# VectorE's turn rotated, and the second attention block without values, in a 16-image hybrid kernel on one core

## The chip, the cores and the metric

The kernel runs on one core of a Trainium2 chip. The metric is device time in microseconds (us) of one execution; for a kernel it is the median of several executions. TensorE (PE) multiplies matrices into PSUM, VectorE (DVE) and ScalarE (ACT) work on vectors, GpSimd (POOL) takes powers and issues scattered DMAs here, and SyncE (SP) issues the plain loads. The engines run their own programs and wait for each other on semaphores.

## The reference

For 16 images of 128 channels and 32 x 32 positions (1024 tokens of 128 numbers each), three blocks follow each other, each with a residual:

```
x = x + linear_attention(group_norm(x))                      # block A: elu+1 features, 8 heads
t = tokens(x)
t = t + block_B(layer_norm(t))                               # block B: see below
t = t + experts(layer_norm(t))                               # block C: top 2 of 8 experts

block_B(u):  q, k, v = split(u @ W_qkv + b_qkv)              # q, k minus their own mean
             q2 = normalise(q*q / sum(q*q))                  # over channels
             k2 = k*k / sum(k*k);  k2 = k2 / norm over tokens
             kv = k2^T v                                     # 128 x 128
             out = (v + q2 @ kv / sqrt(N)) @ W_out + b_out
```

## The kernel before, in words

The blocks run as a software pipeline over the 16 images. One pass of the pipeline is called a turn. In turn i an engine works on several images at once: `im[0]` is image i, `im[1]` image i-1, and so on, each in a later step. Each engine has its own `turn_body`, a fixed list of steps; the order within an engine is that list and nothing else. Turns 0 to 5 are written out, turns 6 to 15 are a hardware loop of two turns per pass (5 passes, so each engine takes a branch back 4 times), and the last turns are written out again. After them the 135 expert tiles follow ("the expert part"), which begin when TensorE has got through the last image's block B.

Steps that matter here, by engine, in the order of the turn. They bear the block's letter.

- TensorE: `a_attend(1)`, `a_group_mean`, `a_group_var`, `b_key_value(1)`, `c_transpose(0)`, `b_query_turned`, `a_query`, `b_kv_sums`, `c_transpose(1)`, `b_key_norm`, `a_key_value(0)`, `b_kv_out`, `c_router`, `b_output`, `b_transpose(0)`, `a_key_value(1)`, `b_transpose(1)`, `c_ranks`, `b_query`, `a_kv_sums`, `a_attend(0)`, `b_key_value(0)`. Keys and values of four token tiles at a time are made by `b_key_value(half)`: per pair of tiles one bias matmul and two matmuls of 256 columns (128 for the keys, 128 for the values). `b_kv_sums` sums the 8 tiles' values times keys, `b_kv_out` multiplies by `W_out`, and `b_output` (2 bias matmuls, 16 of 128 columns) makes the block's result.
- ScalarE: `b_query_norm`, `b_key_value(0)` (4 squares with their sums, 1 copy of the values), `c_normalise` (8 instructions; it makes the tiles that `c_transpose` on TensorE turns), `b_key_value(1)`, `c_weight_exp`, `c_transpose(0)`, `b_key_fourth`, `a_query`, `c_transpose(1)`, `b_kv_out`, `b_query_turned`, `a_key_value(0)`, `b_norm`, ...
- VectorE: `c_weights`, `b_kv_out` (it writes `KVO`, which `b_output` on TensorE needs: line 1226), `b_norm_shift`, `a_key_value(0)`, `c_router`, `b_output` (it adds the block's result to the tokens: line 1230), `c_norm`, `a_key_value(1)` (line 1132, needed by `a_kv_sums` on TensorE), `a_stats`, `a_kv_sums` (1139), ..., `b_query_scale`, `a_normalise`, `b_key_scale` (1191 to 1195), `b_key_norm` (1201), `b_norm` (1166 to 1180), `a_query` (1126). Ahead of turn 16 come 5 small instructions of the expert table, and behind it `early_tiles` (lines 1382 to 1402), the rest of that table; both are in `before` and `after` of VectorE's program.
- GpSimd: per turn 16 scattered DMAs, the roots and inverse roots that VectorE's norms need.

Lines 444 and 447 are the helpers of TensorE's matmuls and transposes, line 756 that of ScalarE's activations, line 1553 GpSimd's power.

Of the kernel before, what the change touches and what calls it, by code (L numbers as in the profile page):

```python
# [27 lines left out]
P = 128  # L28
# [22 lines left out]
ARENA = 17408  # L51
# [23 lines left out]
def build(nc, x, xt, consts, weights, w1, w2, b2, tid, out):  # L75
    with ExitStack() as ctx:
# [23 lines left out]
        wkc = sb("wkc", [3 * P])  # L100
        wvo = sb("wvo", [P])

        q_bias3, kv_bias3, out_bias3 = (sb(f"{k}_bias3", [HALF * P], BF16) for k in ("q", "kv", "out"))
# [34 lines left out]
        U, UT, Q2, Q2C = (cut(POS) for _ in range(4))  # L138
        split = [U[:, 0:4 * P], U[:, 4 * P:8 * P], UT[:, 0:4 * P]]
# [3 lines left out]
        KVT = cut(P + 2)  # L143
# [76 lines left out]
        def apart(eng):  # L220
# [17 lines left out]
        ut_psum, ut_ready, bq_psum, q2_ready, q4_ready, bkv_psum, bkv_sb = (  # L238
            sem(n) for n in "ut_psum ut_ready bq_psum q2_ready q4_ready bkv_psum bkv_sb".split())
        k2_inv, k2n, k4, k4_sums, qs_rt, q_scaled, qt_psum, qt_sb = (  # L240
            sem(n) for n in "k2_inv k2n k4 k4_sums qs_rt q_scaled qt_psum qt_sb".split())
        kvt_psum, kn_psum, kvt_sb, kn_rt, kvo_psum, kn_inv = (
            sem(n) for n in "kvt_psum kn_psum kvt_sb kn_rt kvo_psum kn_inv".split())
# [198 lines left out]
        def _(pe):  # L442
# [67 lines left out]
            def b_transpose(half):  # L510
                def step(n, h, p):
                    pe.wait_ge(u_ready, n + 1)
                    if some(2 * n + half):
                        pe.wait_ge(ut_ready, 2 * n + half)
                    for j in range(HALF):
                        t = half * HALF + j
                        last = turn(PU[:, j * P:(j + 1) * P], U[:, t * P:(t + 1) * P])
                    last.then_inc(ut_psum, 1)
# [17 lines left out]
            def b_key_value(half):  # L536
                def step(n, h, p):
                    if half:
                        pe.wait_ge(bkv_sb, 2 * n + 1)
                    else:  # L540
                        pe.wait_ge(q2_ready, n + 1)
                    for j in range(HALF):
                        t = half * HALF + j
                        if j % 2 == 0:
                            bias(PB[:, j * 2 * P:(j + 2) * 2 * P], kv_bias3)
                        last = mm(PB[:, j * 2 * P:(j + 1) * 2 * P], UT[:, t * P:(t + 1) * P], wkc[:, P:3 * P],
                                  start=False, stop=(j % 2 == 1))
                    last.then_inc(bkv_psum, 1)
                return step

            def b_query_turned(n, h, p):
                pe.wait_ge(q_scaled, n + 1)
                pe.wait_ge(bkv_sb, 2 * n + 2)
# [4 lines left out]
            def b_kv_sums(n, h, p):  # L558
                pe.wait_ge(k2n, n + 1)
                pe.wait_ge(bkv_sb, 2 * n + 2)  # L560
                if some(n):
                    pe.wait_ge(kvo_ready, n)
                for t in range(TILES):
                    last = mm(PSB[:, 0:P], KV[:, t, P:2 * P], K2N[:, t, :], start=(t == 0), stop=(t == TILES - 1))
                last.then_inc(kvt_psum, 1)

            def b_key_norm(n, h, p):
                pe.wait_ge(k4_sums, n + 1)
                if some(n):
                    pe.wait_ge(kvt_sb, n)  # L570
                mm(PSB[:, P:P + 1], k4s, ones[:, 0:1]).then_inc(kn_psum, 1)
# [44 lines left out]
            def turn_body(im):  # L616
# [6 lines left out]
                if im[2]:  # L623
                    b_key_value(1)(*im[2])
# [10 lines left out]
                if im[2]:  # L635
                    b_key_norm(*im[2])
                if im[0]:
# [21 lines left out]
                if im[1]:  # L659
                    b_key_value(0)(*im[1])  # L660
# [60 lines left out]
            b_key_value(1)(*last_image)  # L721
# [4 lines left out]
            b_key_norm(*last_image)  # L726
            b_kv_out(*last_image)
# [26 lines left out]
        def _(act):  # L754
# [30 lines left out]
            def b_norm(n, h, p):  # L785
# [3 lines left out]
                if some(n):  # L789
                    act.wait_ge(q4_ready, n)  # L790
                apart(act)
                for t in range(TILES):
                    last = act_of(U[:, t * P:(t + 1) * P], t_tile(n, t), ACT.Identity, bias=nmB[:, t:t + 1],
# [22 lines left out]
            def b_query_norm(n, h, p):  # L816
                act.wait_ge(q2_ready, n + 1)
                act.wait_ge(ut_psum, 2 * n + 2)
# [886 lines left out]
```

## Time and profile before

| what | value |
|---|---|
| median of 3 runs | 1200.84 us (1194.58 to 1203.2) |
| the profiled execution's own time | 1193.47 us |
| span of its instructions | 1191.6 us |
| busy share of the span | PE 88%, DVE 54%, ACT 61%, POOL 56% |
| mean granted TensorE clock | 0.942 |

The profiled execution is a little faster than the fastest of the three timed runs. All times inside the span count from its first instruction. The image turns take the span up to about 650 us, the expert part the rest.

### The profile page before, as it was taken

The numbers are of one execution on the slowest core, as the hardware profiler recorded it, in microseconds if no ns is written. First come the engines' busy times: TensorE is split into PE (matmuls) and PEld (weight loads), VectorE is DVE, ScalarE is ACT, GpSimd is POOL, SyncE is SP. The second block draws the span as 40 slices with busy tenths as digits, with TensorE's granted clock in tenths as the row PEclk, the third lists the DMA queues.
The fourth block names the chain that finished last, engine by engine and source line by source line (L and its number), as shares of the span: only waits on it lengthen the run. The fifth ranks groups of instructions, "written<-read, shape, count | busy, mean of one in ns | idle before, by whom it ended". The sixth has DMA issues, their size and how long they took to land.

```text
span 1191.6 us, 26858 instructions
## 1 busy us (share of the span) xinstructions
PE 1045.0 (88%) x6730; PEld 909.1 (76%) x6731; DVE 648.8 (54%) x2561; ACT 723.8 (61%) x2142; POOL 663.5 (56%) x612
## 2 busy tenths in 40 slices
PE   4778988898988989888858989999999999999990
PEld 2656777776767767676646979999999999999990
DVE  5336877876768777778765542222222222227765
ACT  1256776776667666676735645555555555558883
POOL 0002276666766667666756656666665555555551
PEclk9789998998889998899978999999999999999996
DMA  7101021120221202210121212322222222256756
GB/s 291 36 1 36 36 73 64 62 69 26 72 70 56 67 29 66 72 41 28 37 60 37 66 58 85 117 81 81 81 81 74 72 72 72 72 168 223 277 196 228
DMA packets 50460, 102.22 MB, mean 86 GB/s; under 512 B 12460, under 2 KB 30902, under 8 KB 50128
## 3 DMA queue, kind: packets, MB, share of 16 engines
q1 hardware_dynamic: 31104, 58.93, 15.7%
q0 software_dynamic: 16832, 34.12, 8.3%
q10 hardware_dynamic: 2448, 8.39, 1.7%
q14 instruction: 57, 0.47, 0.1%
q8 instruction: 19, 0.31, 0.1%
HBM read 57.70 MB, written 44.60 MB: 86 GB/s over the span
## 4 chain that ended last, share of the span: by engine, by line
PE 72%; DVE 11%; issue 5%; ACT 5%; DVEq 1%; DMA 0%; POOLq 0%; POOL 0%; ACTq 0%; SPq 0%
PE psum L444 68%; ACT arena L756 5%; PE psum L447 4%; DVE arena L1166 2%; DVE arena L1195 2%; DVE arena L1126 1%; DVE arena L1171 1%; DVE arena L1526 1%; DVE arena L1226 0%; DVE arena L1517 0%; DVE arena L1139 0%; DMA arena<-y_dram 0%; DVE arena L1193 0%; DVEq L1166 0%; ACT xn L756 0%
## 5 line engine op out<-in xcount | busy, mean ns | idle before, releaser
L756 ACT ACTIVATE arena<-psum 128x128 f32<-128x128 f32 (+4 forms) x647 | 272.9, 455 | 359.3 <-PE psum L447 254.1
L444 PE MATMUL psum<-arena 128*128 128x256 f32 (+3 forms) x2104 | 422.9, 341 | 18.1 <-DVE arena L1140 8.4
L444 PEld LDWEIGHTS psum<-arena 128*128 128x128 f32 x2104 | 344.8, 201 | 52.2 <-issue 13.7
L1635 POOL DMA_INDIRECT y_dram<-arena x270 | 271.7, 1006 | 199.1 <-issue 112.7
L1592 POOL DMA_INDIRECT slots_dram<-xn,pos x256 | 257.9, 1007 | 78.6 <-issue 78.6
L444 PEld LDWEIGHTS psum<-w_all,arena 128*128 128x128 f32 x2160 | 262.1, 192 | 7.3 <-issue 0.4
L444 PE MATMUL psum<-w_all,arena 128*128 x2160 | 262.9, 275 | 0.0
L756 ACT ACTIVATE arena<-psum,arena 128x256 f32<-128x256 f32 x540 | 235.3, 474 | 13.5 <-PE psum L444 9.3
L1475 DVE TENSOR_TENSOR arena<-psum,b_all 128x256 f32<-128x256 f32 x135 | 57.3, 425 | 254.6 <-PE psum L444 253.2
L1553 POOL TENSOR_TENSOR arena<-arena,m_half 128x1 f32<-128x1 f32 (+2 forms) x48 | 97.0, 2020 | 142.4 <-DVE arena L1114 100.4
L444 PE MATMUL psum<-wkc,arena 128*128 128x256 f32 (+1 forms) x512 | 112.3, 353 | 0.0
L447 PE MATMUL psum<-cst,arena 128*128 128x128 f32 x526 | 89.0, 276 | 23.2 <-ACT arena L756 23.2
L444 PE MATMUL psum<-wts,arena 128*128 128x256 f32 (+2 forms) x544 | 100.3, 331 | 9.0 <-ACT arena L756 9.0
L444 PEld LDWEIGHTS psum<-wts,arena 128*128 128x128 f32 x544 | 85.1, 199 | 20.3 <-ACT arena L756 13.1
L444 PEld LDWEIGHTS psum<-wkc,arena 128*128 128x128 f32 x512 | 75.8, 193 | 26.2 <-issue 22.5
L1467 DVE COPY arena<-w_all 128x512 f32 x135 | 57.8, 428 | 68.3 <-PE psum L444 32.2
L447 PEld LDWEIGHTS psum<-cst,arena 128*128 128x128 f32 x526 | 64.0, 143 | 29.7 <-issue 16.6
L1553 POOL TENSOR_TENSOR arena<-arena,p_half 128x8 f32<-128x8 f32 (+1 forms) x32 | 36.6, 1144 | 84.1 <-ACT arena L756 83.8
L444 PE MATMUL psum<-wvo,arena 128*128 128x128 f32 x256 | 68.3, 358 | 0.0
L756 ACT ACTIVATE arena<-arena 128x128 f32<-128x128 f32 x144 | 54.6, 380 | 20.3 <-DVE arena L1195 19.1
L756 ACT ACTIVATE arena<-t_all,arena 128x128 f32 (+1 forms) x128 | 50.9, 481 | 21.3 <-DVE arena L1186 21.3
L444 PEld LDWEIGHTS psum<-wvo,arena 128*128 128x128 f32 x256 | 52.4, 254 | 10.8 <-issue 10.8
(167 smaller groups left out, 1001.4 us busy)
## 6 DMA issues: line engine op xcount, KB each, us to landing
arena<-slots_dram SPq DMA_DIRECT2D x135, 132.0 KB, 2.1
arena<-y_dram SPq DMA_DIRECT2D x30, 512.0 KB, 4.4
arena<-in_x SPq DMA_DIRECT2D x16, 512.0 KB, 4.2
t_all<-in_xt SPq DMA_DIRECT2D x16, 512.0 KB
out_dram<-arena ACTq DMA_DIRECT2D x15, 512.0 KB, 4.0
y_dram<-arena POOLq DMA_INDIRECT x270, 2.3
w_all<-in_w SPq DMA_DIRECT2D x2, 2048.0 KB, 13.5
slots_dram<-xn,pos POOLq DMA_INDIRECT x256
```

The source lines that it names most:

```text
L444: return nc.tensor.matmul(o, lhsT, rhs, start=start, stop=stop)
L447: return nc.tensor.transpose(o, ap, C["ident"])
L756: return nc.scalar.activation(o, i, f, **kw)
L1126: v.scalar_tensor_tensor(QF, QF, 1.0, QR, ALU.min, ALU.add).then_inc(q_feat, 1)
L1166: last = v.bn_stats(bs[:, t, :], t_tile(n, t))
L1171: last = v.bn_aggr(mv[:, t, :], bs[:, t, :])
L1195: v.tensor_tensor(K2N, K2, bc(rk, P, 2), ALU.mult).then_inc(k2n, 1)
L1467: v.tensor_copy(W1C[p], w1_all[:, ds(e, 1), :].rearrange("p o h -> p (o h)"))
L1475: v.tensor_tensor(YS[q], tiles(PY[y_bank(t, q)], SUB), b2_all[:, ds(e, 1), :].broadcast_to([P, SUB, P]), ALU.add).then_inc(y_ready, 1)
L1553: return g.tensor_tensor(o, i, e[:, 0:i.shape[1]], ALU.pow)
L1592: g.indirect_dma_start(slots_dram, bass.IndirectOffsetOnAxis(ap=pos[k][p][:, t:t + 1], axis=0), XN[k][p][:, t, :], None).then_inc(xs_done[ ...
L1635: g.indirect_dma_start(y_dram, bass.IndirectOffsetOnAxis(ap=XS[q][:, j, P:P + 1].bitcast(U32), axis=0), YS[q][:, j, :], None, bounds_check ...
```

## The change

In block B the values are no longer made. Since v = u W_v + b_v, the sum of k2 times v over tokens equals (sum of k2 times u) W_v plus (sum of k2) b_v, and W_v W_out was in the kernel already as the folded map `wvo`. So:

- `b_key_value(0)` and `b_key_value(1)` become one `b_key` (2 bias matmuls, 8 of 128 columns), with one wait and one handing over; ScalarE's squares are 8 in a row and the 2 copies of values are gone.
- `b_kv_sums` multiplies the keys with the normalised tokens `U` (and a column of ones) in place of the values; its result `S2` is copied by ScalarE, turned by TensorE (`b_sums_turned`), copied by ScalarE again, and `b_kv_out` multiplies by `wvo`.
- On VectorE `b_kv_out` gets one more instruction (`KB`, the bias part), its last one takes two inputs, and a small copy `b_key_root` for the keys' norm stands between the two parts of `b_norm`.
- VectorE's list is rotated: the turn now begins with `b_output` (line 1230 before) and ends with `b_kv_out`, `b_norm_shift`, `a_key_value(0)`, `c_router`, `c_weights`; `c_weights` goes from ahead of `b_kv_out` to the end.
- `U` gets its own two spare columns, so the squares of the queries go to another buffer.

```
@@ TensorE
-            def b_key_value(half):
...
+            def b_key(n, h, p):
+                pe.wait_ge(q2_ready, n + 1)
+                for j in range(2):
+                    bias(PB[:, j * 512:(j + 1) * 512], k_bias3)
+                    for t in range(j * HALF, (j + 1) * HALF):
+                        last = mm(PB[:, t * P:(t + 1) * P], UT[:, t * P:(t + 1) * P], wkc[:, P:2 * P], start=False,
+                                  stop=(t % HALF == HALF - 1))
+                last.then_inc(bk_psum, 1)
...
-                    last = mm(PSB[:, 0:P], KV[:, t, P:2 * P], K2N[:, t, :], start=(t == 0), stop=(t == TILES - 1))
-                last.then_inc(kvt_psum, 1)
+                    last = mm(PSB[:, 0:P + 1], K2N[:, t, :], U[:, t, 0:P + 1], start=(t == 0), stop=(t == TILES - 1))
+                last.then_inc(s2_psum, 1)
...
+            def b_sums_turned(n, h, p):
+                pe.wait_ge(s2_sb, n + 1)
+                turn(PSB[:, 0:P], S2[:, 0:P]).then_inc(s2t_psum, 1)
...
-                pe.wait_ge(kvt_sb, n + 1)
-                mm(PSB[:, 0:P], KVT[:, 0:P], W["wout"]).then_inc(kvo_psum, 1)
+                pe.wait_ge(s2t_sb, n + 1)
+                mm(PSB[:, 0:P], S2T, wvo[:, :]).then_inc(kvo_psum, 1)
@@ ScalarE
+            def b_key(n, h, p):
+                act.wait_ge(bk_psum, n + 1)
...
+                for t in range(TILES):
+                    last = act_of(K2[:, t, :], PB[:, t * P:(t + 1) * P], ACT.Square, accum_out=k2s[:, t:t + 1])
+                last.then_inc(bk_sb, 1)
...
+                act_of(S2[:, 0:P + 1], PSB[:, 0:P + 1], ACT.Copy).then_inc(s2_sb, 1)
...
+                act_of(S2T, PSB[:, 0:P], ACT.Copy).then_inc(s2t_sb, 1)
@@ VectorE
+            def b_key_root(n, h, p):
+                dv.wait_ge(kn_psum, n + 1)
...
+                v.tensor_copy(kn, PU[:, 0:1]).then_inc(kn_sb, 1)
...
+                dv.wait_ge(s2_sb, n + 1)
+                v.tensor_scalar(KB, bvo[:, :], S2[:, P:P + 1], nri, ALU.mult, ALU.mult).then_inc(kn_inv, 1)
...
-                v.tensor_scalar(KVO, PSB[:, 0:P], nri, None, ALU.mult).then_inc(kvo_ready, 1)
+                v.scalar_tensor_tensor(KVO, PSB[:, 0:P], nri, KB, ALU.mult, ALU.add).then_inc(kvo_ready, 1)
@@ VectorE, turn_body
-                if im[5]:
-                    c_weights(*im[5])
-                if im[3]:
-                    b_kv_out(*im[3])
-                if im[2]:
-                    b_norm_shift(*im[2])
-                if im[1]:
-                    a_key_value(0)(*im[1])
-                if im[4]:
-                    c_router(*im[4])
                 if im[3]:
                     b_output(*im[3])
...
                 if im[1]:
+                    b_norm_stats(*im[1])
+                if im[2]:
+                    b_key_root(*im[2])
+                if im[1]:
                     b_norm(*im[1])
                 if im[0]:
                     a_query(*im[0])
+                if im[2]:
+                    b_kv_out(*im[2])
+                if im[1]:
+                    b_norm_shift(*im[1])
+                if im[0]:
+                    a_key_value(0)(*im[0])
+                if im[3]:
+                    c_router(*im[3])
+                if im[4]:
+                    c_weights(*im[4])
```

How it moves instructions shows at three places. The first is ScalarE in turn 5, from the squares of the queries' squares (`128x128 x8` from arena) on; `xn_1<-t_all` is `c_normalise`, `128x4x128` a copy of values. Before:

```order
L756 ACTIVATE arena<-arena 128x128 x8
L756 ACTIVATE arena<-psum 128x128 x4
L756 ACTIVATE arena<-psum 128x4x128
L756 ACTIVATE xn_1<-t_all,arena 128x128 x8
L756 ACTIVATE arena<-psum 128x128 x4
L756 ACTIVATE arena<-psum 128x4x128
L756 ACTIVATE ex<-dl 128x8
L756 ACTIVATE arena<-psum 128x512
L756 ACTIVATE arena<-arena 128x1024
```

The same stretch of ScalarE after the change:

```order
L761 ACTIVATE arena<-arena 128x128 x8
L761 ACTIVATE arena<-psum 128x128 x8
L761 ACTIVATE xn_1<-t_all,arena 128x128 x8
L761 ACTIVATE ex<-dl 128x8
L761 ACTIVATE arena<-psum 128x512
L761 ACTIVATE arena<-arena 128x1024
L761 ACTIVATE arena<-psum 128x1024 x2
L761 ACTIVATE arena<-psum 128x129
```

All eight squares of the keys now stand ahead of `c_normalise`, where four and a copy stood, and nothing of the keys stands behind it. The second place is VectorE at the head of the hardware loop, where the branch back lands. Before:

```order
L1180 TENSOR_SCALAR arena<-arena 128x8
L1126 SCALAR_TENSOR_TENSOR arena<-arena 128x1024
L287 UNCONDITIONAL_BRANCH
L287 ISA
L1320 TENSOR_SCALAR e<-ex 128x8
```

And VectorE there after the change; the last two rows belong to the adding of the block's result (line 1257 now), lines 1347 to 1351 are `c_weights`:

```order
L1316 TENSOR_TENSOR arena<-cst,arena 128x64 x2
L1322 TENSOR_TENSOR ohs<-arena 128x64
L1347 TENSOR_SCALAR e<-ex 128x8
L1349 RECIPROCAL wt<-e 128x8
L1351 TENSOR_TENSOR wt<-ex,wt 128x8
L293 UNCONDITIONAL_BRANCH
L293 ISA
L1257 ISA
L1257 TENSOR_TENSOR t_all<-t_all,psum 128x1024
```

The loop's head has moved from ahead of `c_weights` and `KVO` to behind `KVO`, `c_router` and `c_weights`. The third place is VectorE behind turn 16, at the end of the expert table. Before, `KVO` of image 14 (line 1226) follows the table:

```order
L1402 TENSOR_TENSOR avail<-start 128x8
L1320 TENSOR_SCALAR e<-ex 128x8
L1322 RECIPROCAL wt<-e 128x8
L1324 TENSOR_TENSOR wt<-ex,wt 128x8
L1219 TENSOR_SCALAR arena<-arena 128x1
L1221 RECIPROCAL arena<-arena 128x1
L1226 TENSOR_SCALAR arena<-psum,arena 128x128
```

After the change VectorE has `c_weights` of that turn and then the table; the adding (line 1257) follows the table's last row:

```order
L1347 TENSOR_SCALAR e<-ex 128x8
L1349 RECIPROCAL wt<-e 128x8
L1351 TENSOR_TENSOR wt<-ex,wt 128x8
L1413 TENSOR_TENSOR upto<-fits,cst 128x64
L1414 TENSOR_REDUCE cum<-upto 128x8
L1421 TENSOR_TENSOR arena<-cst,cum 128x704
```

Image 14's `KVO`, which stood behind the table, now stands ahead of it, and the adding of image 14's result now stands behind it.

## Rows read from the trace of the kernel before

**Rows 1.** The page: TensorE's busy time, share, instructions; then TensorE's granted clock by slices.
```profile
PE 1045.0 (88%) x6730; PEld 909.1 (76%) x6731; DVE 648.8 (54%) x2561; ACT 723.8 (61%) x2142; POOL 663.5 (56%) x612
...
PEclk9789998998889998899978999999999999999996
```
**Rows 2.** Chain that ended last (start, us): TensorE's `b_output`, first of 34 records.
```profile
164.51 6.24 PE psum L444 x34
...
199.66 7.56 PE psum L444 x34
...
236.08 6.24 PE psum L444 x34
...
273.25 6.68 PE psum L444 x34
...
529.90 6.28 PE psum L444 x34
...
565.85 4.65 PE psum L444 x34
```
**Rows 3.** Windows of 2 us: busy of PE, PEld, DVE, ACT, POOL, PEclk, DMA.
```profile
166.00:168.00 2.00, 2.00 (x12) 2.00 (x10) 1.71 (x25) 2.00 (x6) 1.47 (x2) 0.50 0.22 76
```
**Rows 4.** Timeline of TensorE, one turn (start, us, what, count, idle before and releaser).
```profile
139.19 0.37 PE L444 MATMUL psum<-q_bias,onesb 3*128 3x512 bf16 x1 [0.51 <-issue]
...
141.89 1.95 PE L444 MATMUL psum<-arena 128*128 128x129 f32 x16
...
145.49 0.39 PE L444 MATMUL psum<-kv_bias,onesb 3*128 3x512 bf16 x1
...
148.15 1.09 PE L444 MATMUL psum<-arena 128*128 128x136 f32 x8
...
150.24 0.38 PE L444 MATMUL psum<-kv_bias,onesb 3*128 3x512 bf16 x1
...
153.08 0.66 PE L447 MATMUL psum<-cst,xn 128*128 128x128 f32 x4
154.88 1.06 PE L447 MATMUL psum<-cst,arena 128*128 128x128 f32 x8 [1.14 <-ACT arena L756]
...
164.51 0.37 PE L444 MATMUL psum<-out_bias,onesb 3*128 3x512 bf16 x1 [0.76 <-DVE arena L1226]
```
**Rows 5.** Timeline of ScalarE in the same turn.
```profile
148.35 0.28 ACT L756 ACTIVATE arena<-psum 128x128 f32<-128x128 f32 x1 [1.61 <-PE psum L444]
...
149.37 0.61 ACT L756 ACTIVATE arena<-psum 128x512 f32<-128x512 f32 x1
149.84 3.19 ACT L756 ACTIVATE xn<-t_all,arena 128x128 f32<-128x128 f32 x8
```
**Rows 6.** Timeline of VectorE in the same turn.
```profile
136.10 1.21 DVE L1230 TENSOR_TENSOR t_all<-t_all,psum 128x1024 f32<-128x1024 f32 x1
...
140.83 0.68 DVE L1132 SCALAR_TENSOR_TENSOR arena<-arena 128x512 f32<-128x512 f32 x1
...
149.39 0.16 DVE L1107 COPY arena<-psum 128x2 f32<-128x2 f32 x1 [1.18 <-PE psum L444]
...
154.77 0.17 DVE L1191 TENSOR_SCALAR arena<-arena 128x8 f32<-128x8 f32 x1 [0.32 <-ACT arena L756]
...
157.56 1.96 DVE L1201 TENSOR_REDUCE arena<-arena 128x128 f32<-128x1024 f32 x1 [1.12 <-ACT arena L756]
...
163.11 0.17 DVE L1320 TENSOR_SCALAR e<-ex 128x8 f32<-128x8 f32 x1
...
163.63 0.15 DVE L1219 TENSOR_SCALAR arena<-arena 128x1 f32<-128x1 f32 x1
...
164.01 0.35 DVE L1226 TENSOR_SCALAR arena<-psum,arena 128x128 f32<-128x128 f32 x1
```
**Rows 7.** Timelines of VectorE and of TensorE where the loop branches back.
```profile
271.59 0.17 DVE L1320 TENSOR_SCALAR e<-ex 128x8 f32<-128x8 f32 x1 [1.96 <-issue]
...
273.25 0.58 PE L444 MATMUL psum<-out_bias,onesb 3*128 3x512 bf16 x1 [3.07 <-DVE arena L1226]
```
**Rows 8.** Timelines of VectorE and of TensorE behind turn 16.
```profile
596.40 0.22 DVE L1382 TENSOR_TENSOR upto<-fits,cst 128x64 f32<-128x64 f32 x1
...
605.22 0.35 DVE L1226 TENSOR_SCALAR arena<-psum,arena 128x128 f32<-128x128 f32 x1
...
605.71 0.58 PE L444 MATMUL psum<-out_bias,onesb 3*128 3x512 bf16 x1 [8.74 <-DVE arena L1226]
...
615.91 0.37 PE L444 MATMUL psum<-q_bias,onesb 3*128 3x512 bf16 x1 [0.51 <-issue]
```

More of the change, by code:

```diff
@@ L50 @@
 ROW = 132
-ARENA = 17408
+ARENA = 17600
 PAD_DEST = 4 * TOKENS
@@ L516, in step @@
                         t = half * HALF + j
-                        last = turn(PU[:, j * P:(j + 1) * P], U[:, t * P:(t + 1) * P])
+                        last = turn(PU[:, j * P:(j + 1) * P], U[:, t, 0:P])
                     last.then_inc(ut_psum, 1)
@@ L534, in b_query @@
                 last.then_inc(bq_psum, 1)
-            def b_key_value(half):
[L537 to L549, printed above, removed]
+            def b_key(n, h, p):
[6 more added lines that the diff above has]
+                last.then_inc(bk_psum, 1)
             def b_query_turned(n, h, p):
                 pe.wait_ge(q_scaled, n + 1)
-                pe.wait_ge(bkv_sb, 2 * n + 2)
+                pe.wait_ge(bk_sb, n + 1)
                 for t in range(TILES):
@@ L659, in turn_body @@
                 if im[1]:
-                    b_key_value(0)(*im[1])
+                    b_key(*im[1])
             def before(i):
@@ L1086, in second_block @@
                     v.tensor_copy(out_bias3[:, j * P:(j + 1) * P], first[:, 3 * P:4 * P])
-                for j in range(2):
-                    last = v.tensor_copy(kv_bias3[:, j * 2 * P:(j + 1) * 2 * P], first[:, P:3 * P])
+                for j in range(HALF):
+                    last = v.tensor_copy(k_bias3[:, j * P:(j + 1) * P], first[:, P:2 * P])
+                last = v.memset(U[:, :, P:P + 2], 1.0)
                 chain(last)
@@ L1173, in norm_stats, with b_norm_stats @@
                 dv.wait_ge(have_mv, n + 1)
-            def b_norm(n, h, p):
-                dv.wait_ge(t_l0, 2 * n + 2)
-                norm_stats(n, bsB, mvB, lnb_bs, lnb_mv)
+            def b_norm_stats(n, h, p):
+                dv.wait_ge(t_l0, 2 * n + 2)
+                apart(dv)
+                for t in range(TILES):
+                    last = v.bn_stats(bsB[:, t, :], t_tile(n, t))
+                last.then_inc(lnb_bs, 1)
+            def b_norm(n, h, p):
+                dv.wait_ge(lnb_bs, n + 1)
+                apart(dv)
+                for t in range(TILES):
+                    last = v.bn_aggr(mvB[:, t, :], bsB[:, t, :])
+                last.then_inc(lnb_mv, 1)
+                dv.wait_ge(lnb_mv, n + 1)
                 if some(n):
@@ L1483, in _ @@
             before_last, last_image = image(IMAGES - 2), image(IMAGES - 1)
-            c_weights(*image(IMAGES - 3))
-            b_kv_out(*last_image)
-            c_router(*before_last)
             dv.wait_ge(w1_scaled, 1)
```

111 lines of the change are left out of this document (57 added, 54 removed).

## The prediction

> **What bounds the kernel now.** I read the page first, then the chain that ended last, then the timelines of one turn. The page shows TensorE busy 88% of the span with 0.942 of its clock [rows 1]. The expert part behind 650 us is TensorE alone at full clock, and the change does not touch it; what it can give or cost must come from the image turns. There the chain gives a turn's length as the distance from one `b_output` on TensorE to the next, and shows a second thing: the same 34 records of `b_output` take 4.65 us at 565.85 but 6.2 us or more in the eleven turns from 164.51 to 529.90 [rows 2] (six of the twelve rows stand there, the first and the last of the eleven among them). The difference is the clock: a window inside such a stretch has 0.50, that is 1.2 instead of 2.4 GHz [rows 3]. Those eleven rows sum to 75.3 us; less 11 x 4.65 that is 24.1 us of half clock, all on the path, since TensorE goes straight on from `b_output` to the transposes and queries of the next image.
>
> Taking that off, a turn has a floor: (199.66 - 164.51) - 1.59 = 33.56 and (236.08 - 199.66) - 2.91 = 33.51 us. The next one, (273.25 - 236.08) - 1.59 = 35.58, is 2.0 longer; in it VectorE sits 1.96 us at the loop's branch back, straight ahead of `c_weights` and `KVO`, and TensorE waits 3.07 us for `KVO` [rows 7]. So the 401.3 us from 164.51 to 565.85 are 11 x 33.5 + 24.1 + 4 branches x 1.95, and 0.9 more (the first five instructions of the expert table ahead of turn 16's `KVO`).
>
> What sets the floor is not TensorE. In the turn of [rows 4 to 6] TensorE waits 0.76 us ahead of `b_output` for `KVO`, and VectorE runs from 149.39 to 164.36 with two waits, 0.32 and 1.12 us, both for ScalarE's work on the keys. That chain (VectorE's attention, query and key scaling, the fourth powers, the key norm, the next image's statistics, `KVO`) is the bound; TensorE is the bound only from `b_output` to `a_attend`.
>
> **Keys in one piece.** On TensorE `b_key_value` took 145.49 to 148.15 and 150.24 to 153.08, 2.66 and 2.84 us [rows 4]. The new `b_key` has the form of `b_query`, 139.19 to 141.89, 2.70 us. So 2.8 us of TensorE's work go in each turn; one transpose of 0.1 to 0.4 us comes. But in the turn's order the freed time lies just ahead of `c_transpose(0)`, and that waits for ScalarE's `c_normalise`. ScalarE now does 8 squares ahead of it: four took 148.35 to 149.37, so eight end at 150.4, then 3.19 us of `c_normalise` to 153.6 [rows 5]. TensorE's 2.84 us of work become a wait of 3.4 us, and `c_transpose(0)` starts at about 153.65 where it started at 153.08. Behind it `b_query_turned` no longer waits its 1.14 us: 154.1 for 154.88. VectorE's 0.32 us at line 1191 goes, so the keys' scaling ends about 0.3 us sooner. That is all that the 2.8 us are worth at full clock.
>
> **The clock.** From the end of `a_attend(1)` at 149.2 to 153.65 TensorE has now only the two tiny group matmuls, 4.4 us almost without work. In the trace the clock fell to half ahead of or in `b_output` in eleven turns, each time behind a stretch of `b_kv_out`, the small `c_router` matmuls and a wait of 0.8 to 3 us; the 1.14 us wait amid transposes at 154.88 was never followed by half clock. The new stretch is longer and emptier than all of those except the branch turns, so I expect half clock from somewhere in 151 to 155, for about as long as it lasted at `b_output`, 3 to 6 us (twice the 1.59 and 2.91 us lost there). TensorE's work there (turned queries, `a_query`, `b_kv_sums`) then runs 1.5 to 3.2 us late, 2.3 in the middle. Of this about 1.5 us is covered: the key norm was ready at 159.7 and is now needed at about 161.2, behind VectorE's statistics. So the delay of a turn is 0 to 1.7 us; I take 0.8. In return TensorE now comes late to `c_router` and goes on without a pause into `b_output`, so that this runs at full clock. The Trainium skill, page "TensorE: Matmul & The Clock Gate", section "Why this matters for your kernels", says to avoid idle gaps between bursts of matmuls because the clock goes back to half behind them. It speaks against a step that empties TensorE where it waits anyhow, and its full price is in the fourth case below.
>
> **VectorE's own work.** `c_weights` takes 163.11 to 163.63, 0.52 us, ahead of `KVO` [rows 6], and leaves. `KB` and the small copy `b_key_root` come: the nearest rows are 0.15 us (line 1219, 128x1) and 0.35 us (line 1226, 128x128 from PSUM), so 0.3 to 0.7 together; I take 0.4. The `KVO` with two inputs I take at 0.35 as before; it cannot be below 0.15, and twice as long would cost 0.35. `c_weights` now stands between `c_router` and the adding at 136.10, which had no wait at full clock; line 1132 behind it ends at 141.5 and `a_kv_sums` begins at 141.89 behind `b_query` [rows 4, 6], so 0.4 of its 0.5 us are covered and 0.1 to 0.2 shows. With the 0.3 of the keys the sum is -0.3 - 0.5 + 0.4 + 0.2: -0.2, between -0.6 and +0.4 a turn. I count nothing.
>
> Longer is the way from `b_kv_sums` to `KVO`: copy, transpose, copy (ScalarE 0.25 us each, by four squares in 1.02), instead of one copy. It is covered: TensorE has `a_key_value(0)` and ScalarE `c_transpose` in between, and VectorE reaches `KVO` only behind statistics and `a_query`. If that cover went, it would cost about 0.6 us. GpSimd's key root now waits for VectorE's copy near 161.4; before it came at 161.1 behind its scattered DMAs, so what queues behind it (the next norm's power) moves 0.3 us, and that has room ahead of `b_norm_shift`.
>
> **The branch.** Its 1.96 us move behind `KVO`, ahead of the adding (line 1230). If `b_output` runs at half clock, VectorE waits for it there anyway and four times 1.95, 7.8 us, are won. At full clock the adding had no wait (136.10), and the stall reaches `a_kv_sums` through line 1132: nothing is won. I take nothing, with 0 to -7.8.
>
> **The expert table.** Behind turn 16 VectorE computes it from 596.40 to 604.1 and TensorE waits 8.74 us for `KVO` of image 14 [rows 8]. After the change `KVO` is written at about 597.5, and the table delays only the adding, which ends at 598.3 + 3.2 (`c_router`) + 0.5 + 7.7 + 1.2, about 611. `b_query` of the last image begins then, not at 615.91: 4 to 5 us sooner, but after 6 us of idling, so that it runs at half clock (+2.7). The keys in one piece win it back: one handing over less between TensorE and ScalarE, at half clock. I take -5 in all, between -2 and -8.
>
> **The sum.** -24.1 for `b_output` at full clock, +9.6 for 12 turns (from the first with `c_transpose`) x 0.8 at the new place, 0 for the branch, 0 for VectorE, -5 for the table: -19.5 us. From the profiled execution's own 1193.47 us that gives 1174. The three timed runs lay 1 to 10 us above it, median 1200.84; I put the median after at 1180.
>
> **Rivals.** Second: TensorE's saving counts in full, because something else fills or shortens the wait for `c_normalise`. 16 x 2.8 + 5 = 50 us, 1150. Against it stands the row of `c_normalise`, which follows all the squares in ScalarE's order. Third: the half clock costs at the new place what it cost at the old, or stays at `b_output` and the new one is covered. Then 24.1 us stay, the branch is covered (-7.8), the table gives 5: about 1188, 1184 to 1197 with VectorE's bounds. For it speaks that the wait ahead of `b_output` can remain about 1 us if TensorE is not late. Fourth, slower: half clock at both places. TensorE starts late at `c_transpose(0)`, pays the upper 1.7 us in 12 turns (20.4), and still waits over 0.7 us for `KVO` each time, so that the 24.1 us stay too. With -5 that is +15, 1216. It decides where `KVO` comes more than 0.7 us behind `c_router`. Fifth, the change does not do what it says: the rotation alone acts and turns stay as they are; this gives the times of the third and is counted there.
>
> **How the numbers follow.** Forecast 0.50, its own range 1162 to 1198 (the new delay 0 to 1.7 and the table -2 to -8, branch 0 to -7.8). TensorE in full 0.08. Third 0.28. Fourth 0.14. Faster by over 1% (under 1188.8; 1% is about what a measurement of this kernel can tell from no change): 0.43 of the forecast, 0.08, and 0.12 of the third, 0.63. Within 1%: 0.06, 0.16 and 0.03, 0.25. Slower: 0.01 of the forecast and 0.11 of the fourth, 0.12. The range of 1160 to 1205 leaves out most of the second and the fourth.
>
> **What would show it.** In the changed profile: TensorE's `c_transpose(0)` waits about 3.4 us for ScalarE in every steady turn, and windows right behind it show 0.5 of the clock; the 34 records of `b_output` take about 4.65 us; turns are 34 to 34.5 us long, 2 more at a branch; TensorE's wait of 8.74 us at image 14 is gone and one of some 7 us stands ahead of the last `b_query`. I am wrong if `b_output` stays over 6 us, or if the wait for `c_normalise` is under 2 us.

## The result, and the profile after

The changed kernel takes 1183.57 us (median of 4, 1180.53 to 1184.16) against 1199.56 us of the kernel before beside it (median of 4): a ratio of 0.9864, interval 0.9823 to 0.9905. It is faster by 16 us where 19.5 us were forecast. The profiled execution took 1184.16 us, its span is 1182.2 us. Between the two profiled executions (1193.47 and 1184.16 us) the gain is 9.3 us, and the traces can explain no more than that.

First the page and the waits, which answer to [rows 1]. Columns of the waits: engine, what it was about to write, the line; the releaser; us in total, times, longest.

```profile
PE 1015.3 (86%) x6714; PEld 906.8 (77%) x6715; DVE 656.3 (56%) x2596; ACT 710.7 (60%) x2126; POOL 678.7 (57%) x612
...
PEclk8679888888998999899979999999999999999996
```
```profile
PE psum L453 <- ACT xn L761: 50.6, 14, 5.3
PE psum L450 <- DVE t_all L1257: 15.4, 6, 5.8
```

TensorE has 29.7 us less work, and one wait, new, holds 50.6 us: `c_transpose(0)` for ScalarE's `c_normalise`. The timeline of TensorE in one turn shows it, with the half clock behind it (it answers to [rows 4], and the window to [rows 3]):

```profile
222.00 0.38 PE L450 MATMUL psum<-arena,cst 128*128 128x1 f32 x2 [0.57 <-DVE arena L1117]
225.77 1.11 PE L453 MATMUL psum<-cst,xn 128*128 128x128 f32 x4 [3.39 <-ACT xn L761]
226.68 1.91 PE L453 MATMUL psum<-cst,arena 128*128 128x128 f32 x8
228.38 2.86 PE L450 MATMUL psum<-arena,wts 128*128 128x512 f32 x4
...
237.48 0.38 PE L450 MATMUL psum<-out_bias,onesb 3*128 3x512 bf16 x1
```
```profile
225.80:227.80 2.00, 2.00 (x10) 2.00 (x11) 1.93 (x5) 0.60 (x1) 1.70 (x2) 0.50 0.11 36
```

At 0.50 of the clock the four transposes of `c_transpose(0)` take 1.11 us and the eight of `b_query_turned` 1.91, where they took 0.66 and 1.06. The chain that ended last shows what became of `b_output` [rows 2]: 4.65 us, as in all turns of the loop (4.65 to 4.67), and no wait ahead of it at 237.48.

```profile
99.52 4.65 PE psum L450 x34
...
381.97 4.65 PE psum L450 x34
```

What does not fit stands at the loop's branch, which answers to [rows 7]. The starts of `b_output` from 237.48 on are 271.72, 309.91, 343.73 and 381.97 in the timeline of TensorE: turns of 34.24, then 38.19, 33.82 and 38.24 us. VectorE's and TensorE's timelines in the long one:

```profile
276.41 0.17 DVE L1351 TENSOR_TENSOR wt<-ex,wt 128x8 f32 x1
279.80 1.22 DVE L1257 TENSOR_TENSOR t_all<-t_all,psum 128x1024 f32 x1 [3.22 <-issue]
```
```profile
281.16 0.37 PE L450 MATMUL psum<-q_bias,onesb 3*128 3x512 bf16 x1 [1.96 <-DVE t_all L1257]
281.46 2.02 PE L450 MATMUL psum<-wkc,arena 128*128 128x128 f32 x8
```

VectorE stands still 3.22 us, not 1.96, and the adding of `b_output`'s result comes that much later; TensorE waits 1.96 us for it and then takes 2.02 us for eight matmuls of 1.16. In the kernel before, the branch followed `a_query`, whose row stands just ahead of that of [rows 7]:

```profile
268.41 1.22 DVE L1126 SCALAR_TENSOR_TENSOR arena<-arena 128x1024 f32<-128x1024 f32 x1
```

From the start of the last instruction ahead of the branch to the start of the first behind it, 271.59 - 268.41 = 3.18 us passed before and 279.80 - 276.41 = 3.39 us after. So the branch itself took almost as long in both kernels. Before, 1.22 us of it lay under `a_query`; now it follows an instruction of `c_weights` of 0.17 us, and nearly all of it is idle time.

The table, last [rows 8]: the 8.74 us ahead of `b_output` are gone, and `b_query` of the last image begins at 604.86, where it was 615.91.

```profile
590.74 0.37 PE L450 MATMUL psum<-out_bias,onesb 3*128 3x512 bf16 x1 [0.17 <-DVE arena L1253]
...
604.86 0.58 PE L450 MATMUL psum<-q_bias,onesb 3*128 3x512 bf16 x1 [5.84 <-DVE t_all L1257]
```

From the two traces: the 401.3 us from the third to the fourteenth `b_output` became 558.70 - 168.69 = 390.0, the 75.7 us to the sixteenth (641.56 - 565.85) became 72.2, and the third `b_output` comes 4.2 us later.

### The profile page after: what moved, and what is told of

It reads as the page before. It is cut to its first block, busy times and chain, and to the rows that moved or that the text cites. A ratio compares the mean times of both kernels' runs of the same rounds, so it can differ in the third digit from the quotient of the medians.

```text
span 1182.2 us, 26840 instructions
## 1 busy us (share of the span) xinstructions
PE 1015.3 (86%) x6714; PEld 906.8 (77%) x6715; DVE 656.3 (56%) x2596; ACT 710.7 (60%) x2126; POOL 678.7 (57%) x612
## 4 chain that ended last, share of the span: by engine, by line
PE 66%; issue 10%; POOL 7%; DVE 6%; ACT 5%; DMA 0%; DVEq 0%; POOLq 0%; ACTq 0%; SPq 0%
PE psum L450 60%; PE psum L453 6%; POOL slots_dram L1620 5%; ACT arena L761 2%; ACT xn L761 2%; POOL arena L1581 2%; DVE arena L1554 1%; DVE arena L1545 0%; DVE t_all L1257 0%; DVE mi L1307 0%; DMA arena<-y_dram 0%; DVE arena L1146 0%; DVE arena L1302 0%; DVEq L1493 0%; DMA y_dram<-arena 0%
## 5 line engine op out<-in xcount | busy, mean ns | idle before, releaser
L761 ACT ACTIVATE arena<-psum 128x128 f32<-128x128 f32 (+4 forms) x631 | 256.8, 445 | 372.1 <-PE psum L453 236.5
L450 PEld LDWEIGHTS psum<-arena 128*128 128x128 f32 x2104 | 335.6, 196 | 55.1 <-issue 14.6
L1620 POOL DMA_INDIRECT slots_dram<-xn,pos x256 | 276.2, 1079 | 78.6 <-issue 78.3
L453 PE MATMUL psum<-cst,arena 128*128 128x128 f32 x542 | 107.1, 310 | 9.3 <-ACT arena L761 5.8
L450 PE MATMUL psum<-wts,arena 128*128 128x256 f32 (+1 forms) x512 | 96.9, 331 | 8.7 <-ACT arena L761 8.7
L453 PEld LDWEIGHTS psum<-cst,arena 128*128 128x128 f32 x542 | 79.3, 163 | 13.0 <-ACT arena L761 5.8
L450 PE MATMUL psum<-wkc,arena 128*128 128x128 f32 x512 | 82.5, 310 | 0.0
L453 PE MATMUL psum<-cst,xn 128*128 128x128 f32 x128 | 25.7, 336 | 53.9 <-ACT xn L761 53.9
L450 PE MATMUL psum<-wvo,arena 128*128 128x128 f32 x288 | 59.8, 290 | 1.1 <-ACT arena L761 1.1
L453 PEld LDWEIGHTS psum<-cst,xn 128*128 128x128 f32 x128 | 17.8, 169 | 55.4 <-ACT xn L761 38.0
```

The lines of the kernel that those rows point to most:

```text
L450: return nc.tensor.matmul(o, lhsT, rhs, start=start, stop=stop)
L453: return nc.tensor.transpose(o, ap, C["ident"])
L761: return nc.scalar.activation(o, i, f, **kw)
L1620: g.indirect_dma_start(slots_dram, bass.IndirectOffsetOnAxis(ap=pos[k][p][:, t:t + 1], axis=0), XN[k][p][:, t, :], None).then_inc(xs_done[ ...
```

## The experiments

"Ten turns" in the table is the distance on TensorE from the fourth `b_output` to the fourteenth (before: 199.66 to 565.85). "Stall" is VectorE's idle time ahead of its first instruction behind the first of four branches. "Ahead" counts VectorE's records in the trace ahead of the loop. Ten turns and stall are those of one profiled execution each; for the changed kernel written out it was the fastest of four (1167.8 us), for `b_key` in the hole the fastest of ten (1191.9 us). In the kernel before and with the algebra alone the branch follows `a_query`, which hides a part of it, in the others `c_weights`, which does not; so stalls compare only within each of these groups.

| kernel | us | ratio to before, interval | ten turns, us | stall, us | ahead |
|---|---|---|---|---|---|
| before | | | 366.2 | 1.96 | 540 |
| changed | 1183.6 | 0.9864 (0.9823 to 0.9905) | 355.5 | 3.22 | 603 |
| rotation alone | 1173.9 | 0.9815 (0.9788 to 0.9843) | 345.1 | 0.64 | 585 |
| algebra alone | 1185.1 | 0.9904 (0.9880 to 0.9929) | 355.8 | 1.93 | 556 |
| changed, loop written out | 1170.7 | 0.9792 (0.9760 to 0.9824) | 341.4 | no branch | |
| changed, `b_key` in the hole | 1202.8 | 1.0060 (1.0030 to 1.0089) | 365.0 | 3.24 | 603 |
| the same, written out | 1183.7 | 0.9849 (0.9763 to 0.9935) | 351.1 | no branch | |
| before, loop written out | 1176.0 | 0.9837 (0.9790 to 0.9883) | 343.8 | no branch | |
| written out, hole filled, 3 rows | 1174.6 | 0.9816 (0.9771 to 0.9861) | 341.5 | no branch | |
| rotation, `KVO` early | 1177.1 | 0.9858 (0.9792 to 0.9924) | 345.2 | 0.53 | 585 |
| rotation, 18 memsets ahead | 1190.3 | 0.9956 (0.9930 to 0.9983) | 359.6 | 4.05 | 603 |
| rotation, memsets inside | 1184.0 | 0.9892 (0.9837 to 0.9947) | 349.7 | 3.26 | 621 |
| changed, 227 memsets ahead | 1171.2 | 0.9796 (0.9763 to 0.9830) | 341.3 | 0.54 | 830 |
| written out, hole filled, 128 rows | 1183.5 | 0.9895 (0.9859 to 0.9932) | 353.2 | no branch | |

### The two halves of the change apart

```diff
 # rotation alone: the kernel before, with
-c_weights, b_kv_out, b_norm_shift, a_key_value(0), c_router    # at the head of VectorE's turn
+b_kv_out, b_norm_shift, a_key_value(0), c_router, c_weights    # at its end
 # algebra alone: the changed kernel, with the + line put back to the - line
```

> The kernel before with VectorE's turn rotated and nothing else: c_weights goes from the head of the turn to its end, the loop's branch and the expert table fall behind KVO instead of ahead of it. Theory (the gain needs the algebra; the rotation is worth the table and pays at the branch): the table gives about -3.5 us, c_weights' three instructions of together 0.57 us leave the path of KVO in 15 turns, 0 to -8, and the four branches cost up to 2.4 us more each, 0 to +10, so 1195 to 1204 us against 1199.6, and b_output still has lengths above 5 us in most turns. Rival (the rotation is the whole gain): b_output's wait of 0.76 us is what brings the half clock on, c_weights' 0.57 us is nearly all of that wait, so without it b_output runs at 4.65 us everywhere and the time is 1177 to 1188 us.

> The changed kernel with VectorE's turn not rotated: key sums over tokens, keys in one piece, but c_weights, the branch and the table ahead of KVO as before. Theory: TensorE waits about 3.4 us at c_transpose(0) for c_normalise and runs at half clock behind it, b_output is at 4.65 us except at the branches and the table; it lacks the table's 3.5 us, pays 0 to 8 us for c_weights ahead of KVO and wins back up to 10 us at the branches, so 1175 to 1192 us. Rival (half clock at both places, since without the rotation KVO is still late): b_output stays at 6.2 us and longer and the time is 1200 us or more.

The rotation alone took 1173.9 us, below both of its forecasts, and 10 us less than the whole change (6 by the ratios, whose intervals just overlap); the algebra alone took 1185.1, within its theory, with `b_output` at 6.2 us only behind the branches. So the halves do not add, and together, as these kernels stand, they are worse than one of them. Neither reason given for the rotation holds: its `b_output` stays at 6.2 us in most turns, behind a wait of 0.25 us. What differs is the branch. VectorE's timeline there:

```profile
276.59 0.17 DVE L1324 TENSOR_TENSOR wt<-ex,wt 128x8 f32 x1
277.40 1.22 DVE L1230 TENSOR_TENSOR t_all<-t_all,psum 128x1024 f32 x1 [0.64 <-PE psum L444]
```

It is the same branch at the same place in the turn as in the changed kernel, and instead of 3.22 us idle by "issue" there are 0.64 us, and those for `b_output`.

### The branch, taken away

```diff
-    with eng.Fori(LOOP0, IMAGES // 2) as h:      # VectorE only
-        for p in range(2): body(images(h, p))
+    for i in range(2 * LOOP0, IMAGES): body(images(i // 2, i % 2))
```

> The changed kernel with VectorE's turns all written out, so without its four backward branches; the other engines keep their loops. Theory: the 3.22 us stall at the adding of b_output's result goes at the four branches, with the 1.96 us wait of b_query and the half clock behind it, so the four turns of 37.0 to 38.6 us become 33.8 us and the time falls by 4 x 4.4 = 17 us, to 1166 us. Rival (written-out instructions come no faster than looped ones, the stall is paid elsewhere): 1180 us or more, with idle time on VectorE put down to issue in other turns.

> The kernel before with VectorE's turns all written out, so without its four backward branches, nothing else. From the runs before this one: the kernel with the rotation alone took 1173.9 us, and its branch was over in 0.3 us where the kernel before lost about 3.0 us from the branch to the next instruction. Theory A (the rotation gained mostly by a cheap branch): the written-out loop takes nearly the same, 1176 to 1182 us. Theory B (the branch is worth its 1.95 us of idle time at four places and no more, the rotation gained by c_weights' 0.57 us ahead of KVO and by the table): 1188 to 1193 us, and b_output's wait of about 1.0 us and its half clock stay in the turns between.

Both fell as the theory of a dear branch has it: the changed kernel to 1170.7 us (13 us of the 17 forecast), with all turns between 33.7 and 34.5 us in the loop, and the kernel before to 1176.0. Ten turns lose 366.2 - 343.8 = 22.4 us before and 355.5 - 341.4 = 14.1 us after. In the kernel before each stall of 1.7 to 1.96 us thus cost 5.6 us, and half clock was a part of it: without branches `b_output` ran at full clock in every other turn. TensorE's timeline there:

```profile
274.06 0.37 PE L445 MATMUL psum<-out_bias,onesb 3*128 3x512 bf16 x1 [0.76 <-DVE arena L1227]
...
307.57 0.46 PE L445 MATMUL psum<-out_bias,onesb 3*128 3x512 bf16 x1 [1.01 <-DVE arena L1227]
...
342.45 0.37 PE L445 MATMUL psum<-out_bias,onesb 3*128 3x512 bf16 x1 [0.77 <-DVE arena L1227]
```

Turns of 33.51 and 34.88 us alternate. Without branches on either side the whole change is worth 343.8 - 341.4 = 2.4 us in ten turns; the ratios 0.9837 and 0.9792 differ by 5 us, and their intervals overlap.

### The place of the loop

```diff
 # rotation alone, memsets ahead: at the head of VectorE's program
+for k in range(18): v.memset(spare[:, k:k + 1], 0.0)
 # rotation alone, memsets inside: at the head of a_group_mean
+for k in range(6): v.memset(spare[:, 6 * p + k:6 * p + k + 1], 0.0)
 # the changed kernel: 110 at the head, 117 in the first a_key_value(1)
+for k in range(227): v.memset(spare[:, k:k + 1], 0.0)
```

> The kernel with the rotation alone (1173.9 us; 0.3 us from VectorE's backward branch to its next instruction) with 18 memsets of one column at the head of VectorE's program, where it waits for the constants anyway; the loop's body is unchanged, but it stands as far into the program as in the changed kernel (about 603 records of VectorE ahead of it instead of 585). Theory A (where the loop stands in the program decides what the branch costs): about 3 us at each branch again, 1185 to 1195 us. Theory B (the length of the loop's body decides: 357 records of a pass were cheap, 360 and 368 were not): 0.3 us still, 1172 to 1176 us.

> The kernel with the rotation alone (1173.9 us) with 6 memsets of one column in each turn of VectorE, ahead of a_group_mean, where it waits about 1 us: the loop starts 36 records or so later, and a pass has about 369 records instead of 357, as the changed kernel's 368. Theory A (length decides): about 3 us at each branch, 1185 to 1195 us. Theory B (the place decides, and the start moves here too): either cost can come, so this run speaks only together with the one that pads ahead of the loop; 3 us here with 0.3 us there means length, 0.3 us here rules length out. The memsets themselves lie in the wait and cost 0 to 4 us.

> The changed kernel with 227 memsets of one column put ahead of VectorE's loop, 110 at the head of its program (where it waits about 4 us for the weights) and 117 in the first turn (where it waits 3.9 us for ScalarE): at 0.03 us each, as 18 of them took 0.54 us, 6 us of work inside waits. Nothing in the loop is changed. The loop then begins 245 instructions further on than in the kernel with the rotation alone, where the branch took 0.3 us. Theory A (the place of the loop decides the price of its branch, and cheap places come again further on): 0.3 us at the branches, the four turns of 37 to 38.6 us become 33.8 us, 1168 to 1174 us, as with the loop written out (1170.7 us). Theory B (the cheap place was one of its kind, or the changed kernel's longer body of 368 records fits none): 3 us at the branches and 1180 to 1192 us. The Trainium skill, page Runtime: NRT & Kernel Launch, section Instruction fetch mechanics, states that instructions are fetched ahead in blocks of 256; by it a place 256 instructions on would be like the first.

The 18 memsets, 0.54 us of work in a wait, cost the rotation alone 1173.9 to 1190.3 us; by the ratios, each against its own runs of before, 17 us. Nothing in the loop had changed. The 227 memsets made the changed kernel faster, 1171.2 us, as fast as with its loop written out. VectorE's timelines at the first branch, of the first and of the second:

```profile
274.51 0.17 DVE L1327 TENSOR_TENSOR wt<-ex,wt 128x8 f32 x1
278.74 1.22 DVE L1233 TENSOR_TENSOR t_all<-t_all,psum 128x1024 f32 x1 [4.05 <-issue]
```
```profile
279.63 0.17 DVE L1357 TENSOR_TENSOR wt<-ex,wt 128x8 f32 x1
280.34 1.22 DVE L1263 TENSOR_TENSOR t_all<-t_all,psum 128x1024 f32 x1 [0.54 <-issue]
```

So where the loop stands in VectorE's program decides what its branch takes: cheap with 585 and 830 records ahead of it, dear with 540, 556, 603 and 621. A pass of 368 records was cheap at 830, so its length alone is not the reason. What differs shows in `q14`, a DMA queue that brings instructions. The row of that queue (packets, MB, share) on the pages of the rotation alone, the rotation with 18 memsets, the changed kernel and the changed kernel with 227 memsets:

```profile
q14 instruction: 38, 0.30, 0.1%
```
```profile
q14 instruction: 57, 0.47, 0.1%
```
```profile
q14 instruction: 57, 0.47, 0.1%
```
```profile
q14 instruction: 39, 0.32, 0.1%
```

The difference lies in the loop. From 262 to 540 us the queue brought 19 or 20 packets in each kernel with the dear branch (in the kernel before, two of them between 268.4 and 273 us, at the first branch) and none in the three with the cheap one. So where the branch is cheap the loop runs without fetching instructions, and where it is dear they are fetched in every pass. Written out, the two kernels have 9 and 10 packets in the same stretch and no such stall, so a fetch does not cost this by itself. The run with the memsets inside has the dear branch too, at 1184.0 us a little under its forecast; with the start moved as well, it tells nothing further. The Trainium skill, page "Runtime: NRT & Kernel Launch", section "Instruction fetch mechanics", says: "A taken branch whose target isn't in the current 2-page window forces a DMA fetch of the target page before execution can continue — an ifetch stall." The packets and the idle time put down to issue agree. By the same section of the Trainium skill instructions are fetched in blocks of 256, which would let a cheap place return 256 further on; the two cheap places are 245 records apart, which allows it and does not show it.

With this the halves can be compared at like places. Where the branch is dear, ten turns take 366.2 us before, 359.6 with the rotation (18 memsets ahead), 355.8 with the algebra and 355.5 with both; where it is cheap or gone, 343.8 before, 345.1 with the rotation and 341.3 to 341.4 with both. Rotated or not, the algebra's ten turns are the same while the branch is dear, and the rotation alone gained in its own run because its loop fell on a cheap place.

### The hole on TensorE

```diff
 # TensorE: b_key out of the end of the turn, to behind a_group_var; ScalarE: c_normalise ahead of b_key
+    if im[2]: b_key(*im[2])
     if im[3]: c_transpose(0)(*im[3])
...
-    if im[1]: b_key(*im[1])
```

> The changed kernel with TensorE's b_key moved from the end of the turn to behind a_group_var, into the 3.4 us hole, and on ScalarE c_normalise ahead of b_key's squares. Theory (the saving is lost in the hole): c_normalise can start when VectorE's c_norm_shift is done, about 2.1 us earlier, b_key's 2.8 us of TensorE fill the hole, the half clock behind it goes; the chains that remain (a_attend(1) waiting about 1 us for VectorE's first half, b_query_turned about 1 us for the squares) leave -1 to -2 us a turn over 14 turns: 1155 to 1170 us. Rival (VectorE's chain sets the turn, the hole is only where TensorE waits for it): the 3.4 us wait falls apart into waits at a_attend(1) and b_query_turned, turns stay at 33.7 to 34.3 us, 1180 to 1188 us.

> The changed kernel with b_key moved into the hole (as in the run that took 1202.8 us) and VectorE's loop written out. Theory A (that run lost its time where the branch stall fell into a tighter order, turns of 36.6 to 41.6 us around the branches, while its undisturbed turns were 34.1 to 34.4 us): all turns 34.1 to 34.4 us, 1168 to 1174 us, so the hole was no lever of its own. Theory B (the move itself is bad): turns above 35 us also without a branch, 1185 us or more.

The move costs time, against both forecasts of the first run: 1202.8 us. Without branches it took 1183.7 us, spread from 1171.7 to 1195.0; its interval overlaps that of the kernel with `b_key` in its place, but its turns in the loop are 33.9 to 37.1 us, ten of them 351.1 for 341.4, so theory A of the second run falls. The 3.4 us fell apart at the places that the rival had named, a wait of `a_attend(1)` for VectorE and one of `b_query_turned` for ScalarE. TensorE's timeline in the second run:

```profile
300.32 1.19 PE L451 MATMUL psum<-arena 128*128 128x136 f32 x8 [1.40 <-DVE arena L1161]
302.20 0.38 PE L451 MATMUL psum<-arena,cst 128*128 128x1 f32 x2 [0.57 <-DVE arena L1119]
307.75 1.37 PE L454 MATMUL psum<-cst,arena 128*128 128x128 f32 x8 [1.92 <-ACT arena L763]
```

To price the half clock alone, the hole was then filled with work that nothing waits for:

```diff
 # in c_transpose(0), ahead of its wait for xn_ready; loop written out
+for k in range(12): bias(PC, q_bias3, stop=True)                            # 3 rows
 # or
+for k in range(4): mm(PC[:, 0:3 * P], C["ident"], W["w0"][:, 0:3 * P])      # 128 rows
+mm(PC[:, 0:2 * P], C["ident"], W["w0"][:, 0:2 * P])
```

> The changed kernel with VectorE's loop written out (1170.7 us in its run) and 12 matmuls of 512 columns whose results are thrown away ahead of c_transpose(0), in the hole of 3.4 us. Theory (the half clock behind the hole is what the lost work of TensorE costs): c_transpose(0), b_query_turned and a_query run at full clock, 0.66, 1.06 and 1.88 us instead of 1.11, 1.91 and 2.9, so TensorE is 2.3 us earlier there; KVO is ready only 0.7 us ahead of b_output, so 0.7 us or a little more a turn of it is kept: turns of 33.0 to 33.6 us, 1156 to 1163 us. Rival (the turn is set by a chain that does not pass this clock): turns stay at 34.2 us, 1168 to 1173 us.

> The changed kernel with VectorE's loop written out (1170.7 us) and, ahead of c_transpose(0), four f32 matmuls of 384 columns and one of 256 over all 128 rows (about 3.3 us at a_query's rate of 0.47 us a record of 512 columns), whose results are thrown away. The run with 12 matmuls over 3 rows left a wait of 0.61 us, the half clock came right behind it all the same, and it took 1174.6 us, so it did not price the half clock. Theory (the half clock behind the hole costs a turn about 0.7 us or more): with the hole closed by full matmuls c_transpose(0), b_query_turned and a_query take 0.66, 1.06 and 1.88 us, turns 33.0 to 33.6 us, 1156 to 1163 us. Rival (the chain through ScalarE and VectorE sets the turn, TensorE's clock there does not matter): full clock, but turns of 34 us and a new wait further on, 1168 to 1175 us. If the half clock stays where it was, the question stays open.

The matmuls over 3 rows did not keep the clock, and the time was 1174.6 us. Those over 128 rows did, and the kernel became 13 us slower, 1183.5. TensorE's timelines, first of the hole with 3 rows, then of the hole with 128 rows and `b_output` behind it:

```profile
361.53 2.76 PE L451 MATMUL psum<-q_bias,onesb 3*128 3x512 bf16 x12
364.90 0.65 PE L454 MATMUL psum<-cst,xn 128*128 128x128 f32 x4 [0.61 <-ACT xn L765]
365.40 1.62 PE L454 MATMUL psum<-cst,arena 128*128 128x128 f32 x8
366.81 3.03 PE L451 MATMUL psum<-arena,wts 128*128 128x512 f32 x4
```

```profile
365.02 3.26 PE L451 MATMUL psum<-wts,cst 128*128 128x384 f32 x10
368.46 0.66 PE L454 MATMUL psum<-cst,xn 128*128 128x128 f32 x4 [0.18 <-ACT xn L766]
368.96 1.04 PE L454 MATMUL psum<-cst,arena 128*128 128x128 f32 x8
369.83 1.88 PE L451 MATMUL psum<-arena,wts 128*128 128x512 f32 x4
...
379.46 0.58 PE L451 MATMUL psum<-out_bias,onesb 3*128 3x512 bf16 x1 [1.10 <-DVE arena L1258]
```

With 128 rows TensorE is early, waits 1.1 to 1.4 us for `KVO` in each turn of the loop, and the half clock is back at `b_output`: 6.2 to 7.7 us in most turns. Both theories of that run missed: at full clock behind the hole the turns are 33.5 to 36.7 us. So taking the half clock away behind the hole won nothing. The rows fit this reading, which was not tested apart: the half clock there only fills time that TensorE would wait further on, and keeps it just late enough that `b_output` has no wait ahead of it.

### `KVO` earlier

```diff
 # rotation alone, on VectorE
-    a_query, b_kv_out
+    b_kv_out, a_query
```

> The kernel with the rotation alone (1173.9 us) and on VectorE b_kv_out ahead of a_query, so that KVO is ready 1.2 us sooner. Theory (what is left in that kernel is b_output's half clock, brought on by a wait of 0.25 us for KVO behind c_router): the wait goes, b_output takes 4.65 us instead of 6.20 in the 13 turns, and the turn is 33.0 to 33.4 us instead of 34.34: 1158 to 1165 us. Rival (the half clock follows c_router's small matmuls and not the wait): b_output stays at 6.2 us, 1170 us or more.

The wait for `KVO` went, and `b_output` was at 4.67 us in most turns, but ten turns took 345.2 us for 345.1, and the time was 1177.1: neither forecast holds. The ten `b_output`s lost 4.9 us to half clock for 15.4 in the rotation alone, and the turns became no shorter. What `a_query` lost on VectorE came back as waits of `a_kv_sums` on TensorE, where the rotation alone has 0.3 us of them. The row of TensorE's waits (us in total, times, longest), and one of them in its timeline:

```profile
PE psum L444 <- DVE arena L1132: 8.5, 11, 1.4
```

```profile
313.95 2.05 PE L444 MATMUL psum<-arena 128*128 128x129 f32 x16 [0.69 <-DVE arena L1132]
```

## Why the prediction came out so

The time lay within the range and the sign was right, but partly by luck. The sum of -19.5 us was worked out from the profiled execution, and between the profiled executions the gain is 9.3 us; the rest of the 16 us is mostly the spread of the kernel before, 1193.47 to 1203.2 us. Of its terms the clock's gain (14.5) was put far too high and the branch's (0) too low, and these two offset each other in part.

**Keys in one piece: right.** The forecast wait of about 3.4 us for `c_normalise` measured 3.39 us, and 50.6 us in all. TensorE's 29.7 us less work brought little: all that is not the branch brought 2.4 us in ten turns, by the runs without a branch, and with one execution of each that is not shown to be more than 0.

**The clock: right in place, wrong in size.** The half clock left `b_output` and stands behind the new wait, and turns without a branch are 33.7 to 34.5 us. But the sum won 24.1 - 9.6 = 14.5 us from it, since it took the 24.1 us as "all on the path". They were not. A good part went with the branch: without branches the ten `b_output`s from the fourth to the thirteenth lose 9.6 us to half clock (six rows of 6.20 to 6.28 us) where they lost 22.5 (the eleven rows of [rows 2] without the first). And where an earlier `KVO` took 10.5 us of half clock off `b_output`, waits elsewhere took their place.

**The branch: the step that failed.** It was put at 4 x 1.95 us in the kernel before, with "nothing won" behind the move and "2 more at a branch". It cost 22.4 us before and 14.1 after, 5.6 and 3.5 us for each branch; in the changed kernel's loop turns with a branch are 37.0 to 38.6 us, those between them 33.7 to 33.8. Two things were wrong. The prediction took the idle 1.96 us as the whole branch and carried it to the new place; they are what `a_query` leaves to be seen of 3.18 us, and behind `c_weights` 3.22 us are idle. And the half clock that the stall brings stood under the clock before, on `b_output`, and was left out after, on `b_query`. The stall was also expected to reach TensorE late, at `a_kv_sums`; `b_query` waited for the adding first, 1.96 us.

Of the 10.7 us that the ten turns gained, 8.3 are the lower price of the branch and 2.4 are all the rest. The move behind `KVO` is not what lowered the price: the algebra alone has its branch ahead of `KVO`, as before, and ten turns of 355.8 us against 355.5. What makes the branch cost less beside the algebra is not shown.

**VectorE's own work** was counted at nothing; no run tells it from the other small terms. **The first turns** were put at 0.8 us each; the third `b_output` came 4.2 us later, of which 1.1 lie ahead of the first. There was no half clock to win back there, as the first two `b_output`s took 4.65 us before, too. **The table** gave 3.5 us for the forecast 5, with a wait of 5.84 us for the 7.

Of the rivals, the second is refuted by the 50.6 us of waits and the fourth by `b_output`'s 4.65 us. The third's sum (0 for the clock, -7.8 for the branch, -5 for the table) lies nearer to the measured -2.4, -8.3 and -3.5 than the forecast's own, though its ground for the branch, a wait for `b_output` at half clock, is ruled out by the same 4.65 us. The fifth, that the rotation alone acts, does not hold: with the branch dear the algebra alone gives the ten turns of both. Six versions have medians at least 6 us below both kernels; the fastest are the change with its loop written out (1170.7 us) and with 227 idle memsets (1171.2 us). Which places let the loop run without fetching instructions stays open, and so does whether the remaining difference between the changed kernel and the one before, both without a branch, is more than 0.

## What to carry to other kernels

When a change to an engine's program adds or drops instructions ahead of a loop, compare its branch before and after, ahead of any story about the algorithm. Measure it from the start of the last instruction ahead of it, as idle time alone leaves out what that instruction hides, and count the packets of the instruction queue inside the loop. Write the loop out once, and the price of its branch is known. Price a stall by the turn behind it too, not by its own length: here 1.96 us cost 5.6. Before filling a hole on an engine, ask whether the engine would only wait further on, at a worse place.

## What the runs showed of the hardware

- From the start of VectorE's last instruction ahead of the backward branch to the start of the first behind it 0.70 to 0.81 us passed in three kernels and 3.15 to 4.23 us in six, at the first branch of each. The loop's place in the program alone can decide it: 18 memsets ahead of it changed the kernel's time by 17 us.
- The cheap branch goes with no packet of the instruction queue from 262 to 540 us of the span, the dear one with 19 or 20.
- Behind 2.76 us of matmuls over 3 rows and a wait of 0.61 us the clock was at half level, with `a_query` at 3.03 us; behind 3.26 us of matmuls over 128 rows and a wait of 0.18 us it was full, with 1.88 us. Rows, type and wait differ together, so which of them counts is not shown.
